# The softmax row sums' matmuls and their copy, moved inside steps 10 and 2 of an attention unit

## The edit

On TensorE the sums leave the end of their step and stand right behind the weighted products, ahead of score tiles 2 and 3 and the second maxima tile. In the last unit the weighted products go to the end of the step, and the sums of the unit before it stand between score tiles 1 and 2. On ScalarE the copy of a sum moves from behind exponential 3 to between exponentials 1 and 2 of the next step (the first is number 0; in the last unit's own half 0 it stays behind 3). The counters follow.

```diff
--- before.py
+++ after.py
@@ -497,12 +497,12 @@
 
 
     first = isinstance(u, int) and u == 0
-    return SUSES * u + HG * s + h + (1 if first or s > SUM1 + 1 else 0) + (1 if s > SUM0 + 1 else 0)
+    return SUSES * u + HG * s + h + (1 if first or (s, h) > (SUM1 + 1, 1) else 0) + (1 if (s, h) > (SUM0 + 1, 3 if is_last(u) else 1) else 0)
 
 
 def sum_use(u, h):
 
-    return SUSES * u + HG * (SUM0 + 2) + 1 if h == 0 else SUSES * (u + 1) + (0 if is_last(u) else HG * (SUM1 + 2))
+    return SUSES * u + HG * (SUM0 + 1) + (5 if is_last(u) else 3) if h == 0 else SUSES * (u + 1) + (0 if is_last(u) else HG * (SUM1 + 1) + 2)
 
 
 def is_last(u):
@@ -904,10 +904,10 @@
                             outputs(u - 1, 1)
                         if h == 1 and s == KT:
                             outputs(u, 0)
-                    if s == SUM1 + 1 and exists(u - 1):
-                        sums(u - 1, 1)
-                    if s == SUM0 + 1:
-                        sums(u, 0)
+                        if h == 1 and s == SUM1 + 1 and exists(u - 1):
+                            sums(u - 1, 1)
+                        if h == (3 if is_last(u) else 1) and s == SUM0 + 1:
+                            sums(u, 0)
 
             units(act, unit)
             outputs(LAST, 1)
@@ -1024,22 +1024,21 @@
                     next_scores(0)
                     maxima(early)
                     next_scores(1)
-                    if is_last(u):
-                        next_scores(2)
-                        next_scores(3)
+                    if not is_last(u):
                         weighted(u, r, s)
-                    else:
-                        weighted(u, r, s)
-                        next_scores(2)
+                    if s == SUM1 and exists(u - 1):
+                        sums(u - 1, (r - 1) % RING, 1)
+                    if s == SUM0 and not is_last(u):
+                        sums(u, r, 0)
+                    next_scores(2)
                     if s == ROWS and exists(u + 1):
                         mx.transpose_rows(pe, u + 1, (r + 1) % RING, ident)
                     maxima(late)
-                    if not is_last(u):
-                        next_scores(3)
-                    if s == SUM1 and exists(u - 1):
-                        sums(u - 1, (r - 1) % RING, 1)
-                    if s == SUM0:
-                        sums(u, r, 0)
+                    next_scores(3)
+                    if is_last(u):
+                        weighted(u, r, s)
+                        if s == SUM0:
+                            sums(u, r, 0)
 
             pe.wait_ge(ones_set, 1)
             pe.wait_ge(mx.ones_set, 1)
```

## The program it belongs to

```python
q = _split_head(hidden_state @ Wq.T + bq)      # 16 heads of 32
k = _split_head(hidden_state @ Wk.T + bk)
v = _split_head(hidden_state @ Wv.T + bv)
scores = jnp.einsum('bhqd,bhkd->bhqk', q, k) * scale
probs = jax.nn.softmax(scores, axis=-1)        # exp(..) over its row sum
out = jnp.einsum('bhqk,bhkd->bhqd', probs, v)
```

## The kernel as it stood

| what | value |
|---|---|
| median of three runs | 1529.96 us |
| profiled execution, its time | 1534.28 us |
| its span in the trace | 1532.5 us |
| attention, first to last score product | 320.2 to 1183.7 us |
| TensorE busy, 600 to 700 us | 100.00 of 100 us, granted clock 1.00 |
| ScalarE busy, 600 to 700 us | 66.53 of 100 us |
| GpSimd busy, 600 to 700 us | 85.66 of 100 us |
| copy of the sums (L895) | x32, median 586 ns |

### One profiled run, no edit

How to read it: one execution, slowest core, us unless ns; L and a number is a source line. 1 busy time by engine, 2 the same in 40 slices (tenths; PEclk the granted TensorE clock), 3 DMA queues, 4 the chain that set the end, 5 groups by cost and what they waited for, 6 DMA issues and landing times. The chain is left out here.

```text
span 1532.5 us, 24335 instructions
## 1 busy us (share of the span) xinstructions
PE 1456.5 (95%) x7552; PEld 887.5 (58%) x7552; DVE 1000.4 (65%) x1617; ACT 804.5 (52%) x1448; POOL 930.6 (61%) x386
## 2 busy tenths in 40 slices
PE   6999999989999979999899989999999949999997
PEld 5878888844444434544344534544444328888886
DVE  5534333957767646767576756776765767787885
ACT  5323222136767646666566756666767724444442
POOL 0000000037788858788678768878788727888884
PEclk9999999989999989999999999999999979999998
DMA  7476444750431413422413404413400413444431
GB/s 272 180 213 222 171 171 145 199 154 9 111 77 46 105 33 83 111 56 59 106 38 84 111 11 105 105 42 80 111 10 10 144 30 104 131 133 125 125 116 42
DMA packets 116337, 160.17 MB, mean 105 GB/s; under 512 B 15236, under 2 KB 66052, under 8 KB 116228
## 3 DMA queue, kind: packets, MB, share of 16 engines
q1 hardware_dynamic: 116232, 158.79, 36.8%
HBM read 98.92 MB, written 59.24 MB: 103 GB/s over the span
## 5 line engine op out<-in xcount | busy, mean ns | idle before, releaser
L607 DVE TENSOR_REDUCE m_nmax<-m_pm 128x1 f32<-128x1024 f32 x512 | 606.0, 1219 | 272.0 <-PE m_pm L592 269.8
L884 ACT ACTIVATE a_probs<-a_s 128x512 f32<-128x512 f32 x960 | 530.9, 598 | 252.7 <-PE a_s L966 225.6
L862 POOL TENSOR_TENSOR a_acc_p<-a_acc_p,a_probs 128x2048 f32<-128x2048 f32 x124 | 570.5, 4600 | 14.3 <-ACT a_probs L884 3.2
L966 PE MATMUL a_s<-m_q,m_k 98*128 98x512 f32 x960 | 379.6, 431 | 20.0 <-issue 11.6
L966 PEld LDWEIGHTS a_s<-m_q,m_k 98*128 98x128 f32 x960 | 182.4, 190 | 283.8 <-ACT a_probs L884 199.1
L592 PE MATMUL m_pm<-m_k,m_q 96*128 96x512 f32 x1024 | 326.9, 402 | 9.4 <-issue 6.7
L862 POOL TENSOR_TENSOR a_acc_p<-a_probs 128x2048 f32<-128x2048 f32 x32 | 147.6, 4613 | 260.2 <-ACT a_probs L884 260.2
L976 PE MATMUL a_o<-a_probs,a_vs 128*32 128x512 f32 x2048 | 278.0, 615 | 12.3 <-ACT a_probs L884 12.3
L592 PEld LDWEIGHTS m_pm<-m_k,m_q 96*128 96x128 f32 x1024 | 193.3, 192 | 49.6 <-issue 7.6
L241 POOL TENSOR_TENSOR q_rstd<-q_veps,q_mhalf 128x4 f32<-128x4 f32 x8 | 8.1, 1013 | 228.1 <-DVE q_veps L316 228.1
L77 PE MATMUL q_pp<-q_xT_hi,q_w_hi 128*128 128x512 f32 x256 | 104.0, 406 | 1.4 <-DVE q_xT_lo L324 1.4
(11 more groups left out here) (123 smaller groups left out, 1889.3 us busy)
## 6 DMA issues: line engine op xcount, KB each, us to landing
qk_hi<-q_o_hi SPq DMA_DIRECT2D x64, 256.0 KB, 2.4
qk_lo<-q_o_lo SPq DMA_DIRECT2D x64, 256.0 KB, 2.5
m_q<-qk_hi SPq DMA_DIRECT2D x32, 512.0 KB, 6.5
m_k<-qk_hi SPq DMA_DIRECT2D x32, 512.0 KB, 13.7
v_d<-q_o_v SPq DMA_DIRECT2D x32, 256.0 KB, 2.3
m_q<-qk_lo SPq DMA_DIRECT2D x16, 512.0 KB, 8.6
m_k<-qk_lo SPq DMA_DIRECT2D x16, 512.0 KB, 13.4
a_vs<-v_d SPq DMA_DIRECT2D x16, 512.0 KB, 15.4
```

The lines of the kernel that those rows point to most:

```text
L607: self.nc.vector.tensor_reduce(self.nmax[:, r, m:m + 1], self.pm[:, m % 2], AX.X, ALU.max, negate=True).then_inc(self.taken[m % 2], 1)
L862: nc.gpsimd.tensor_tensor(acc_p[:, h], before, probs[:, (ESTEPS * r + s) % SLOTS], ALU.add).then_inc(padd_done, 1)
L884: nc.scalar.activation(probs[:, (ESTEPS * r + s) % SLOTS, h], score_bank(u, s, h), ACT.Exp, scale=SCALE).then_inc(s_taken, 1)
L966: nc.tensor.matmul(score_bank(u, s, h), mx.k[r][0:STACK, h, kt * P:(kt + 1) * P], mx.q[r][0:STACK, h, half * QH:(half + 1) * QH], start=Tr ...
```

## Timing with the edit

New time over old: 0.9952, so close to no change.

The changed kernel takes 1525.7 us (median of 8 runs, 1520.08 to 1527.89) against 1530.24 us before (8 runs, 1526.73 to 1539.45). The ratio is 0.9952 with a 95% interval from 0.9933 to 0.9972: faster by 0.48%, or 7.3 us of 1530.24, somewhere between 4.3 and 10.3 us. The two medians lie 4.5 us apart, near the low end of that. The forecast of 1520.5 us (range 1515.5 to 1526.5) lies 5.2 us under the median, which falls near the top of the range.

A forecast was written before the change was run, and what follows sets the result against it. The prediction took TensorE to bound the kernel where the change acts. From 1529.96 us it took off 9.9 for switches saved and added 0.3 for the last unit, giving 1520.5 us, range 1515.5 to 1526.5.

The forecast's parts named there:

- TensorE alone sets the pace where the change acts: From 600 to 700 us TensorE is busy for 100.00 of 100 us at clock 1.00, so its time counts.
- a switch between 128-column and 32-column products costs 0.34 us, and that sums behind the weighted products save it: Around the sums on TensorE: entering and leaving a run of 32-column products costs 0.34 us, gone behind weighted products.
- no stall follows from the copy between exponentials 1 and 2: Ahead of the next weighted products: no stall, or a few hundredths of a microsecond; the step keeps 3.06 us.
- the saving comes 29 times: Step 10 (units 0 to 14) and step 2 (units 1 to 14): 0.34 us each, 9.9 us together.
- the last unit loses 0.3 us: In the last unit sums and weighted products part, which adds 0.3 us.

## Looking back

### Why the prediction was right, and where it was not

**That TensorE alone sets the pace where the change acts: right for units 1 to 14, wrong for unit 0.** In the middle of attention TensorE is busy for 100.00 of 100 us both before and after (600 to 700 us, granted clock 1.00), so any time that its products no longer need comes off the end. A unit away from the turns of the unit loop went from 55.07 to 54.41 us. In unit 0 a plain step with three maxima tiles takes 4.17 to 4.19 us instead of 3.06, in both kernels, and TensorE waits in it for VectorE (0.38 us at 341.76 us in the kernel before).

**That a switch between 128-column and 32-column products costs 0.34 us, and that sums behind the weighted products save it: right, and the main cause of the result.** The sums and the weighted products, both of 32 columns, now form one group between 128-column products instead of two, and the 28 steps with sums in units 1 to 14 fell from 5.95-5.99 to 5.62-5.65 us, 9.4 us together. When one score tile was put between the weighted products and the sums, with the sums still in mid-step and their copy one exponential later, these steps went back to 5.96-5.98 us and the kernel took 1531.89 us beside 1532.75 us of the kernel before (ratio 0.9998, interval 0.9988 to 1.0007). When the weighted products were cut into two sets with a score tile between them, each cut step became 0.32 us longer on average than with the sets together (53.0 us over 168 steps), though no sum and no copy had moved. With the sums replaced by bfloat16 constants in the same place, the score tiles beside them still took 0.32 and 0.33 us instead of 0.23, so float32 with its two instructions per product is not the cause. Nor does a change of number type alone show a price: in the projections four float32 transposes of full width between products of another type take 0.90 us with the product ahead and the one behind, what their own paces give. That leaves the width, as far as these runs tell; a 32-column product in the score tiles' own type was not tried.

**That no stall follows from the copy between exponentials 1 and 2: right.** The plain steps stay at 3.06 us, and the steps with sums are shorter by the whole price of the switch. The profile's waits could have misled here: before the change they name the copy of the sums as what the weighted products' weight loads waited for, 31 times, 11.3 us in all. With the score tile between, this wait fell to 0.4 us as in the changed kernel, and nothing was gained. The 0.37 us of each such wait stand ahead of the weighted products in plain steps too, under another name, and in a step of the kernel before (copy from 604.51 to 605.10 us, loads from 605.51) the copy had ended 0.41 us before the weight loads began.

**That the saving comes 29 times: wrong for unit 0.** Its step 10 went from 6.42 to 6.74 us instead of falling by 0.34. That unit has three maxima tiles in such a step, and the sums between them used to give VectorE time for its reductions; now the third waits 0.40 us for VectorE, as in that unit's plain steps, and the step is as long as a plain step of that unit and the sums at their pace (4.17 + 2.58 = 6.75). The prediction read the rows of a middle unit and took them for all units; the saving came 28 times.

**That the last unit loses 0.3 us: right.** There sums and weighted products were parted, and the step went from 4.70 to 5.03 us.

**The time.** Predicted were 9.9 - 0.3 = 9.6 us; the two traces give 9.4 - 0.3 - 0.3 = 8.8 (the 28 steps, less unit 0 and the last unit); the timed ratio 0.9952 is 7.3 us, between 4.3 and 10.3, and the medians differ by 4.5. The median, 1525.7 us, is 5.2 us over the forecast of 1520.5 and 0.8 us inside its range; with runs that spread over 7.8 us, that it fell inside is in part luck. What spreads the runs of the changed kernel from 1520.08 to 1527.89 us wasn't traced run by run; the trace of one execution before and one after shows 5 us of difference in places that the change doesn't touch, the loop turns and the feed-forward stage. So the timed figure is no better than a few microseconds, and the step lengths are the firmer measure of what the change does.

### What to carry to other kernels

Where TensorE is full, put products of the same width next to each other: here a group of 32-column products between 128-column ones cost 0.29 to 0.34 us beyond its own pace, whether it was 24 float32 instructions, 12 of bfloat16 or a set of 256 columns, and the price shows as 0.33 instead of 0.23 us between starts at its edges. A wait that the profile names is worth nothing by itself if the engine streams through it; compare the distances between starts, and look for the same gap where the named releaser is absent. And look at the irregular units one by one, as work that stands between two others may be what gives a third engine its time.

### What the hardware showed that was not expected

The turn of a loop was dear, and its price moved with the program. Units 1 to 12 run as a loop of three units a pass, which turns three times. The kernel before at its first turn, on TensorE's timeline:

```profile
...
549.71 1.06 PE L976 MATMUL a_o<-a_probs,a_vs 128*32 128x512 f32 x8
...
557.74 0.79 PE L966 MATMUL a_s<-m_q,m_k 98*128 98x512 f32 x1 [4.69 <-issue]
...
562.08 1.94 PE L976 MATMUL a_o<-a_probs,a_vs 128*32 128x512 f32 x8
...
```

The same turn in the kernel whose weighted products are cut into two sets of 256 columns, side by side, which has more instructions:

```profile
...
550.09 1.07 PE L980 MATMUL a_o<-a_probs,a_vs 128*32 128x512 f32 x8
...
556.64 0.79 PE L966 MATMUL a_s<-m_q,m_k 98*128 98x512 f32 x1 [3.17 <-issue]
...
558.64 1.94 PE L980 MATMUL a_o<-a_probs,a_vs 128*32 128x512 f32 x8
...
```

The step takes 562.08 - 549.71 = 12.37 us in the one and 558.64 - 550.09 = 8.55 in the other, where a plain one takes 3.07. Part of it is "issue", in which TensorE waited for nothing that the profile shows (4.69 us, and 2.18 more ahead of the next maxima tile, in the one; 3.17 us in the other). Part is the clock: behind the pause, in which TensorE was busy for 0.49 of the 4 us from 552, the kernel before had a granted clock of 0.50, the 1.2 GHz level, from 560 to 568 us and 0.69 from 568 to 572; the other had 0.50 from 556 to 560 us, 0.90 from 560 to 564 and 1.00, the 2.4 GHz level, from 564. The weighted products after the turn take 1.94 us instead of 1.06 in both. Over the three turns (five steps around each) it is 85.5 us against 74.7, which more than covers the 7.9 us by which the one run of the kernel with two sets came out under the kernel before, with plain steps that are no shorter. The number of instructions doesn't decide it: the kernel with bfloat16 sums has fewer than the kernel before (23584 against 24335), and its steps at the turns took 8.51, 8.85 and 8.20 us, against 12.37, 11.21 and 10.79. What makes a turn cheaper was not tried.

In one run the granted clock stayed low under full work. Two kernels cut the weighted products into two sets, and differ only in whether a score tile stands between the sets. A stretch of unit 0 (after the length of the stretch comes TensorE's busy time; the granted clock is the third number from the end), with the sets side by side:

```profile
...
340.00:360.00 20.00, 18.45 (x115) 10.11 (x114) 16.31 (x14) 11.89 (x22) 13.74 (x3) 1.00 0.07 22
...
```

and with a score tile between them:

```profile
...
340.00:360.00 20.00, 20.00 (x80) 9.74 (x84) 9.81 (x9) 7.06 (x13) 13.79 (x4) 0.50 0.03 9
...
380.00:400.00 20.00, 19.61 (x140) 9.12 (x138) 13.88 (x14) 11.34 (x21) 18.04 (x4) 1.00 0.01 3
...
```

There TensorE was busy for 20.00 of 20 us at a granted clock of 0.50 and reached 1.00 only later (0.61 from 360 to 380 us); unit 0 took 82.6 us against 61.6. The stretch before it, 320 to 340 us, had 17.28 of 20 us busy at a mean clock of 0.52, where the kernel without that score tile had 17.51 at 0.78. Why the clock rose late in one of them these runs don't tell.
